# Placing batches 5 to 8 of an aligned residual inside the first attention batch

## What was changed

`EARLY` goes from 6 to 4: four batches are placed and added ahead of attention, and batches 4 to 7 (counted from 0) within its round 0. They no longer use the banks `XP` but a turn of `M` each, at heads 5, 7, 10 and 12. Their matrices are made at heads 3, 6, 9 and 11, they are added, and their statistics taken, at heads 6, 8, 11 and 13. The shared steps of the third group stand at head 14 and 15 of round 0 and heads 0 to 2 of round 1. POOL starts on the first expert's weights in round 1, behind `rope(2)` and when the third group's statistics are finished; before, it was in round 0, behind `rope(1)`, when the last batch was added. ACT's fetch of `b3` waits for four batches in place of eight.

```diff
--- before.py
+++ after.py
@@ -357,6 +357,9 @@
         AT_PREP = {2: "xt", 3: "qkv0", 4: "qkv1", 6: "qt0", 8: "qt1", 9: "kt0", 11: "qt2", 13: "qt3", 14: "kt1"}
         AT_POST = {5: "ot", 7: "y", 10: "ht", 12: "lg", 15: "rk"}
 
+        PLACED = {3: 4, 6: 5, 9: 6, 11: 7}
+        AT_PLACED = {5: 4, 7: 5, 10: 6, 12: 7}
+        ADDED = {6: 4, 8: 5, 11: 6, 13: 7}
         LATE_PREP = {4: "qkv0", 5: "qkv1"}
         LATE_POST = {4: "rr", 9: "hn", 13: "lg2", 14: "lg3", 15: "weights"}
         ROUTED = {1: (0, 2), 3: (2, 2), 5: (4, 2), 6: (6, 1), 7: (7, 1)}
@@ -368,6 +371,8 @@
             for h in range(NH):
                 if h in AT_PREP and b + 1 < B:
                     number[AT_PREP[h], b + 1] = len(number)
+                if b == 0 and h in AT_PLACED:
+                    number["xp", AT_PLACED[h]] = len(number)
                 if h in AT_POST and b >= 1 and (AT_POST[h] != "rk" or b - 1 in ROUTED):
                     number[AT_POST[h], b - 1] = len(number)
 
@@ -376,7 +381,7 @@
             k = number[name, b]
             engine.wait_ge(s_mf[k % 2], k // 2 + 1)
 
-        EARLY = 6
+        EARLY = 4
         JOINT = [(0, 1), (1, 4), (4, 8)]
 
         def joint(b):
@@ -605,8 +610,8 @@
             for b in range(B + 1):
                 if b + 1 < B:
                     rope(b + 1)
-                if b == 0:
-                    pool.wait_ge(s_x1, 2 * B)
+                if b == 1:
+                    pool.wait_ge(s_r2, len(JOINT))
                     pool.wait_ge(s_bT, 1)
                     fetch(0)
                     fetch(1)
@@ -731,13 +736,18 @@
                 act.wait_ge(s_st2, 2 * k + 1)
                 link(act.activation(sd[:, lo:hi], mv[:, lo:hi, 1], ACT.Ln, bias=eps5[:, :]))
                 act.activation(rs[:, lo:hi], sd[:, lo:hi], ACT.Exp, scale=-0.5).then_inc(s_sq2, 1)
+
+            def scales(k):
+                lo, hi = 2 * JOINT[k][0], 2 * JOINT[k][1]
                 act.wait_ge(s_st2, 2 * k + 2)
                 link(act.activation(lnm[:, lo:hi], ms[:, lo:hi], ACT.Ln, bias=eps6[:, :]))
                 act.activation(r2[:, lo:hi], lnm[:, lo:hi], ACT.Exp, scale=-0.5).then_inc(s_sq2, 1)
 
             act.wait_ge(s_padrow, 3)
             deviations(0)
+            scales(0)
             deviations(1)
+            scales(1)
             act.wait_ge(s_w, 16 * NW)
 
             def filled(name, b):
@@ -826,15 +836,17 @@
             act.wait_ge(s_kz, 1)
             for name in PREP:
                 prep(name, 0)
-                if name == "qkv1":
-                    deviations(2)
-            act.wait_ge(s_x1, 2 * B)
+            act.wait_ge(s_x1, 2 * EARLY)
             act.dma_start(b3b[:, :, :], A["b3"].partition_broadcast(P)).then_inc(s_b, 16)
             for b in range(B + 1):
                 for h in range(NH):
                     g = b * NH + h
                     if g % 2 == 1 and 3 <= g < B * NH + 3:
                         evac(g - 3)
+                    if b == 0 and h == 15:
+                        deviations(2)
+                    if b == 1 and h == 1:
+                        scales(2)
                     if h == 8 and b >= 1:
                         post("r3", b - 1)
                     if g < B * NH:
@@ -973,6 +985,13 @@
                                             KS[:, u, j, :, :, :].rearrange("p h a d -> p (h a d)"), identr[:, :])
                 last.then_inc(s_mp, 1)
 
+            def late(b):
+                m = slot("xp", b)
+                pe.wait_ge(s_pm, b + 1)
+                for u in range(2):
+                    last = pe.matmul(m[:, u, :], Pm[:, b, u * P:(u + 1) * P], C[:, b, :], start=True, stop=True)
+                last.then_inc(s_mp, 1)
+
             def wide(t):
                 return t.unsqueeze(1).to_broadcast([P, P // NE, NE])
 
@@ -1034,7 +1053,7 @@
                 if g >= 2:
                     pe.wait_ge(s_pte[g % 2], g // 2)
                 else:
-                    pe.wait_ge(s_x1, 2 * B)
+                    pe.wait_ge(s_x1, 2 * EARLY)
                 f = flat(PTp[g % 2])
                 for j in range(3):
                     last = pe.transpose(f[:, j * P:(j + 1) * P], Pe[:, g % NR, j * P:(j + 1) * P], ident[:, :])
@@ -1060,9 +1079,6 @@
 
             for name in PREP:
                 prep(name, 0)
-                if name == "qkv1":
-                    for b in range(EARLY, B):
-                        placed(b)
             for b in range(B + 1):
                 for h in range(NH):
                     g = b * NH + h
@@ -1074,6 +1090,8 @@
                         pv(g // HPG - 1)
                     if h in AT_PREP and b + 1 < B:
                         prep(AT_PREP[h], b + 1)
+                    if b == 0 and h in AT_PLACED:
+                        late(AT_PLACED[h])
                     if h in AT_POST and b >= 1 and (AT_POST[h], b - 1) in number:
                         post(AT_POST[h], b - 1)
 
@@ -1249,12 +1267,22 @@
                 for u in range(2):
                     dve.tensor_tensor(X[:, 2 * b + u, :], X[:, 2 * b + u, :], XP[b % 2][:, u, :], ALU.add).then_inc(s_x1, 1)
 
+            def add_late(b):
+                k = number["xp", b]
+                dve.wait_ge(s_mp, k + 1)
+                dve.tensor_tensor(X[:, 2 * b:2 * b + 2, :], X[:, 2 * b:2 * b + 2, :], M[k % 2][:, :, :], ALU.add).then_inc(s_mf[k % 2], 1)
+                read_out(dve, "xp", b)
+                for u in range(2 * b, 2 * b + 2):
+                    last = dve.bn_stats(st[:, u, :], X[:, u, :])
+                link(last)
+
             def spread(k):
                 lo, hi = 2 * JOINT[k][0], 2 * JOINT[k][1]
-                dve.wait_ge(s_x1, hi)
-                for u in range(lo, hi):
-                    last = dve.bn_stats(st[:, u, :], X[:, u, :])
-                link(last)
+                if k < 2:
+                    dve.wait_ge(s_x1, hi)
+                    for u in range(lo, hi):
+                        last = dve.bn_stats(st[:, u, :], X[:, u, :])
+                    link(last)
                 for u in range(lo, hi):
                     last = dve.bn_aggr(mv[:, u, :], st[:, u, :])
                 last.then_inc(s_st2, 1)
@@ -1282,12 +1310,8 @@
             add_x(2)
             add_x(3)
             spread(1)
-            place(4)
-            place(5)
             mean_square(1)
-            add_x(4)
             row_scale(1)
-            add_x(5)
             dve.wait_ge(s_w, 16 * NW)
             dve.wait_ge(s_cst, 5)
             dve.wait_ge(s_padrow, 3)
@@ -1445,16 +1469,8 @@
                 dve.tensor_copy(PTs[:, g % (2 * HPG), :], flat(PTp[g % 2])[:, 0:3 * P]).then_inc(s_pte[g % 2], 1)
 
             norms(0)
-            place(6)
-            place(7)
             for name in PREP:
                 prep(name, 0)
-                if name == "qkv1":
-                    add_x(6)
-                    add_x(7)
-                    spread(2)
-                    mean_square(2)
-                    row_scale(2)
             for b in range(B + 1):
                 for h in range(NH):
                     g = b * NH + h
@@ -1466,6 +1482,16 @@
                         evac(g - 3)
                     if g < B * NH:
                         maxima(g)
+                    if b == 0 and h in PLACED:
+                        place(PLACED[h])
+                    if b == 0 and h in ADDED:
+                        add_late(ADDED[h])
+                    if b == 0 and h == 14:
+                        spread(2)
+                    if b == 1 and h == 0:
+                        mean_square(2)
+                    if b == 1 and h == 2:
+                        row_scale(2)
                     if h in LATE_PREP and b + 1 < B:
                         prep(LATE_PREP[h], b + 1)
                     if h in LATE_POST and b >= 1:
```

## What the kernel has to compute

```python
x = x + xattn(ctx_1024, layernorm(x))   # 8 batches, x is 256 x 256, ctx_1024 is 120 x 256 in each
x = x + ffn(layernorm(x))

# xattn, one batch: align the 120 rows of ctx_1024 to the 256 rows of x
D = pairwise_euclidean(small, large)            # 120 x 256
R = dtw_cost(D)                                 # dynamic programming over rows and columns
i_idx, j_idx, valid = backtrack(R, T1, T2)
expanded = zeros((256, d)).at[j_idx].add(small[i_idx] * valid[:, None])

# ffn, one batch
h = x + attention(rms_norm(x, norm1_w), Wq, Wk, Wv, Wo)   # 16 heads, 4 groups, causal, with rope
h = h + moe(rms_norm(h, norm2_w), router_w, router_b, W1, b1, W2, b2, W3, b3)  # 8 experts, top 2
```

## The kernel as it stood

| | before |
|---|---|
| time, median of 3 (lowest to highest) | 916.15 us (913.66 to 919.19) |
| time of the profiled execution | 917.17 us |
| span in the profile | 915.2 us |
| PE busy | 633.1 us (69%) |
| DVE busy | 536.7 us (59%) |
| ACT busy | 342.7 us (37%) |
| POOL busy | 359.7 us (39%) |
| mean granted TensorE clock | 0.867 |

### Profiler output for the unedited kernel

The page is one execution under the profiler, slowest core; times in us unless marked ns, Lnnn a source line. Parts: engine busy times, 40 slices in busy tenths (PEclk is TensorE's granted clock), DMA queues, the critical chain, the costliest instruction groups (busy, mean ns, idle before and its releaser), DMA issues. The chain is left out here.

```text
span 915.2 us, 16168 instructions
## 1 busy us (share of the span) xinstructions
PE 633.1 (69%) x5046; PEld 571.0 (62%) x5046; DVE 536.7 (59%) x1794; ACT 342.7 (37%) x1129; POOL 359.7 (39%) x431
## 2 busy tenths in 40 slices
PE   4400000075888788788874599799999799999994
PEld 3400000044676676666753598789898699999994
DVE  4578879886777866876763145345544344444542
ACT  2300000013777667767661133233333233333331
POOL 5830000065620460550212548664847722325431
PEclk9955555566899999999895699899999899999998
DMA  5231110008300010010100739938579931212221
GB/s 138 39 65 30 28 32 0 14 0 283 131 13 2 18 54 1 30 43 4 45 25 35 208 105 298 294 75 255 165 179 274 271 78 35 30 28 48 56 30 16
DMA packets 63931, 79.49 MB, mean 87 GB/s; under 512 B 22976, under 2 KB 52480, under 8 KB 63744
## 3 DMA queue, kind: packets, MB, share of 16 engines
q0 software_dynamic: 28160, 60.72, 23.9%
q1 hardware_dynamic: 30848, 16.45, 7.8%
q10 hardware_dynamic: 4864, 1.60, 0.7%
HBM read 62.41 MB, written 15.30 MB: 85 GB/s over the span
## 5 line engine op out<-in xcount | busy, mean ns | idle before, releaser
L1104 PE MATMUL bank<-KZ,wsplit 128*128 128x256 f32 x1920 | 249.8, 283 | 18.6 <-POOL wsplit L595 17.1
L1104 PEld LDWEIGHTS bank<-KZ,wsplit 128*128 128x128 f32 x1920 | 238.2, 193 | 20.3 <-issue 20.3
L1515 DVE SCALAR_TENSOR_TENSOR bank<-bank,b2T,X 128x256 f32<-128x256 f32 x160 | 78.8, 493 | 185.1 <-ACT X L865 185.1
L865 ACT ACTIVATE X<-bank,b1T 128x256 f32<-128x256 f32 x160 | 76.0, 475 | 250.8 <-PE bank L1104 248.9
L1119 PE MATMUL bank<-wsplit,QT 128*128 128x256 f32 x960 | 138.8, 284 | 8.8 <-DVE QT L1500 8.8
L1119 PEld LDWEIGHTS bank<-wsplit,QT 128*128 128x128 f32 x960 | 121.6, 188 | 17.5 <-DVE QT L1500 10.2
L1040 PE MATMUL bank<-ident,attention 128*128 128x128 f32 x384 | 69.0, 291 | 37.8 <-ACT attention L823 19.8
L910 PE MATMUL bank<-CE,rowin 8*120 8x15 f32 x2 | 0.6, 364 | 133.9 <-DVE align L1220 133.9
L1027 PE MATMUL bank<-KZ,QT 128*128 128x128 f32 (+1 forms) x256 | 82.3, 346 | 3.9 <-ACT KZ L782 3.9
L595 POOL TENSOR_TENSOR wsplit<-raw,wsplit 128x1024 fp32r<-128x1024 f32 x34 | 80.3, 2384 | 10.7 <-DMA wsplit<-in_W 6.7
L910 PEld LDWEIGHTS bank<-CE,rowin 8*120 8x120 f32 x2 | 0.5, 291 | 134.1 <-DVE align L1220 134.1
(11 more groups left out here) (231 smaller groups left out, 1157.8 us busy)
## 6 DMA issues: line engine op xcount, KB each, us to landing
raw<-in_W POOLq DMA_DIRECT2D x24, 1024.0 KB, 6.6
wsplit<-in_W POOLq DMA_DIRECT2D x24, 1024.0 KB, 10.1
X<-expert_rows SPq DMA_DIRECT2D x21, 256.0 KB, 2.8
expert_rows<-padrow SPq DMA_DIRECT2D x8, 260.0 KB, 2.5
X<-in_x SPq DMA_DIRECT2D x8, 256.0 KB, 5.1
out<-X SPq DMA_DIRECT2D x8, 256.0 KB, 2.1
align<-cum_cost SPq DMA_DIRECT2D x15, 72.0 KB
cum_cost<-align ACTq DMA_DIRECT2D x64, 8.0 KB
```

The costliest lines, as they stand in the source:

```text
L865: act.activation(silu[:, f % 2, :], HB[f % 3][:, 0, :], ACT.Silu, bias=b1T[:, e, f:f + 1]).then_inc(s_silu, 1)
L1104: last = pe.matmul(HB[f % 3][:, j, :], w[:, c, o], x[:, c, :], start=(c == 0 and k == 0), stop=(c == 1 and k == 2))
L1515: dve.scalar_tensor_tensor(HB[f % 3][:, 0, :], HB[f % 3][:, 1, :], b2T[:, e, f:f + 1], silu[:, f % 2, :], ALU.add, ALU.mult).then_inc(s_hb, 1)
```

## Timing with the edit

The edit hardly moved the run time (+0.45%).

| | before | after |
|---|---|---|
| median (lowest to highest), 22 runs each | 916.28 us (906.9 to 920.45) | 919.51 us (916.49 to 925.01) |
| ratio after / before, 95% interval | | 1.0045 (1.0029 to 1.0061) |
| mean granted TensorE clock of the 22 runs after | | 0.864 |

The change makes the kernel slower by 0.45%, some 4 us (916.28 x 0.0045 = 4.1, by the interval 2.7 to 5.6; the two medians differ by 3.2). Of 22 runs of before, taken with the experiments, the mean granted clock was 0.868.

The account below looks back on a forecast made before the run. The prediction took a DVE-held chain of short steps to bound the lead into attention, and all engines in turn to pace attention from there. Its terms, -11 + 6 + 9 = +4 us, gave 920 us, range 912 to 926.

Parts of the forecast that it names:

- The stretch ahead of attention: Before the first query copy: 6.5 us of additions plus an estimated 4.5 of placements and products come off, attention starting about 11 us sooner.
- Round 0: Batch 0 of attention: with late additions and placements it was expected to take 36 us against 30, giving back 6 us.
- The added work on DVE: In batch 0: 8.2 us for four additions with statistics and 3.2 us for four placements, counted as 12 us on DVE's 19.69.
- DVE's wait for the addition in round 1: At `norms(3)` DVE waits 9 to 10 us for POOL's addition to X, holding scores and exponentials; counted as 9 us.
- The arithmetic: In batch 1: POOL's 28.75 us block starts some 3 us in, its addition ends at 33, and DVE needs it at 23.4.
- The way named to the other side: Batch 0 absorbs additions in DVE's idle time, costing 2 us, and the `norms(3)` wait is 6: -11 + 2 + 6, 913 us.

## Looking back

### Why the prediction was right in its direction and sum, and where its terms were off

The change makes the first attention batch start sooner by placing four batches late, within round 0 (a round is the 16 heads of one batch). The main cause of the slowdown is that GpSimd's block of work for the first expert's weights (fetches and three pairs of subtractions at 4.7 us a pair, some 28 us in all) moved with it, from round 0 into round 1. There it ends at 272.5 us, GpSimd's addition of batch 0's attention output to X that stands behind it ends at 273.8, and DVE, which needs that addition before it normalizes batch 3, is idle for 8.57 us; the round takes 40.84 us where it took 31.49. Shown from both sides: the kernel before with only this block late went up by 0.93% (0.63 to 1.23), with 7.20 us of the same wait and round 1 at 41.21 us, and the changed kernel with the fetches in place and the subtractions spread over three later rounds went down to 0.9906 of before (0.9877 to 0.9935), with round 1 at 31.61. The wait is only where GpSimd's lateness first shows: with a fourth buffer Z, so that DVE need not wait for the addition, PE waited 5.61 us for GpSimd's rotation of batch 3 instead, and rounds 1 and 2 together won only 2 us (73.14 against 75.22).

Point by point:

- The stretch ahead of attention was put 11 us shorter: 6.5 for the additions and statistics right ahead of the first query copy, and an estimate of 4.5 for the placements and products of batches 4 to 7 ahead of those. It measured 9.5, from the alignment's result to the first maxima (40.19 to 30.66). The 6.5 us went as said; of the 4.5 only 3 came (26.69 to 23.65 us). DVE had been taken to hold that stretch; with the placements gone it sat idle for 3.96 us ahead of 200.04, until ACT had copied the keys out of PE's bank.
- Round 0 was put at +6 us. It measured +2.0. This is the worst-sized term. The added work on DVE was put at 12 us and is 8.5 (19.65 to 28.14): the 2.71 us of statistics was read as that of two batches, but its x8 is eight tiles, four batches; one batch's takes 0.75. The additions and placements cost 4.5 us of the round (31.91 against 27.44 us, the latter in the kernel before with only the block late), so DVE's idle time took up about half of them. And the block's leaving round 0 gave 2.5 us back (29.92 to 27.44), which the sum did not have at all; 2.3 of them lie at the round's end, where the kernel before ran its last 5 us at a clock of 0.50 behind 1.74 us of PE's idle time, and the kernel with the block late at 1.00 behind 0.89.
- DVE's wait for the addition in round 1 was put at 9 to 10 us, with one or two perhaps caught up and as much perhaps lost to a lower clock, 9 in the sum. It measured 8.57 us of wait, and the round grew by 9.35, with a clock of 0.50 for the 5 us from 275 to 280. The arithmetic (block starts 3 us into the round, addition over at 33, needed at 23.4) came out as 2.9, 32.2 and 23.6: the batch's normalization follows the query copy that ended at 265.2. This is the step that came out nearly as forecast.
- The rounds behind it were left out. Rounds 3 to 6 took 4.6 us more (135.94 against 131.36) in the profiled execution, at a mean clock of 0.95 each where before had one such round and three at 1.00.

So +4 us, 920 us, was met by 919.51 us partly by luck: 4 us too much in round 0 stood against 1.5 too much saved ahead of attention and some us of lower clock that were not counted. The way named to the other side (round 0 costs 2 us, the wait is 6, 913 us) had its first half come true and its second not.

What is not settled is the lower clock in rounds 3 to 6. In the changed kernel it falls behind the same short idle time of PE that the kernel before has too: 1.57 us ahead of the transposes at 369.86 (before at 369.77), with the next 5 us at a clock of 0.66 (before 1.00). Of rounds 3 to 6, four ran at 0.95 in the changed kernel, three with the block moved one round further, two (0.95 and 0.90) with the block released by the last placed batch's addition to X, two in the kernel before with the block late, one before, none with a fourth buffer Z and none with the subtractions spread over three rounds. Each is one profiled execution; the mean clocks over all runs point the same way (0.864 after, 0.868 before, 0.873 with the subtractions spread). No run separates the pause from the moment at which the short idle times fall.

### What to carry to other kernels

When a piece of work moves later, look at everything that was waiting for it: here the late placements and additions cost attention 4.5 us, and the block of weights that had to follow them cost 9. For a long block on a side engine ask two questions, what stands behind it in the same list and what other engines need from there, and which short operations of others it lies over (moved one round further, behind the rotation of batch 3, the block no longer held up the addition, but it lay over DVE's copies and casts of round 2, stretched three of them by 10.9 us, and the kernel took 921.76 us); a block of 28 us that may end much later is better cut into pieces that fit each round's gap. A change that loses 0.45% can hold a gain of 0.9%, hidden by one such wait and the lower clock that came with it. Not all of that gain need be the change's own: 2.5 us of it is what round 0 wins when the block leaves it, and the kernel before with its subtractions spread in the same way was not run.

### What the runs showed of the hardware

DVE's copies and casts within SBUF stood still while GpSimd's subtractions on SBUF ran. With the weights block one round later a copy of 128x512 took 5.70 us in place of 0.43, casts of 128x256 took 4.14 and 2.07 in place of 0.29, and each ended within 0.3 us of the end of GpSimd's pair of subtractions; with the block released by the last placed batch's addition a copy took 2.20 and a cast 4.32. DVE's reads of PSUM beside the first of these pairs (280.43 to 285.11) kept their time: maxima of 0.29 and 0.41 us at 281.68 and 281.89, an addition into QS of 0.68 at 282.22. The Trainium skill, page "SBUF — State Buffer", section "Who interferes with whom", says that a DVE copy or cast in a two-port mode and a GpSimd instruction take turns at one shared pair of ports, and that the one that issues second is fully blocked for the whole of the other's instruction. The trace agrees on the full stop: the cast at 283.19 ended at 285.26, GpSimd's subtraction at 285.11. It shows more than one instruction's hold: the cast at 292.68 let two subtractions of 2.33 us each pass (292.00 to 296.66) and ended at 296.82, and the copy at 285.56, which started behind GpSimd's issue of a DMA at 285.40 and ahead of the subtractions at 286.33, ended behind both of them, at 291.26.

DVE's normalizing of one batch (128x256, two instructions) took 1.58 us beside GpSimd's rotation in the kernel before (at 242.18) and 0.73 with GpSimd idle (at 238.59, with the block late).

TensorE's clock was 1.00 for the 5 us from 260 to 265, 0.80 from 265 to 275 with a pause of 9.02 us in PE's work, and 0.50, its lower level of 1.2 GHz, from 275 to 280. A pause of 1.57 us at the same place of a round was followed by 5 us at 0.66 in the changed kernel and at 1.00 in the kernel before.
